# Half of a convolution as TensorE matmuls, and two thirds of the weights quantized ahead of the state scans

**Trace summary.** One profiled execution on the slowest core, in us unless ns is written; L12 is line 12 of the kernel. 1 busy time (PEld: TensorE's weight loads), 2 busy tenths in 40 slices (PEclk: granted clock), 3 DMA queues, 4 the chain that ended last, 5 costly groups with the idle time before them and its releaser, 6 DMA issues.

```text
span 88.9 us, 1791 instructions; the slowest of 8 cores (88.2 to 88.9 us)
## 1 busy us (share of the span) xinstructions
PE 76.4 (86%) x642; PEld 63.5 (71%) x642; DVE 65.0 (73%) x150; ACT 51.7 (58%) x117; POOL 54.5 (61%) x71
## 2 busy tenths in 40 slices
PE   2999999999989779395899999999799968869940
PEld 2999887556857657274779998879599955469930
DVE  2465479599994899694999999995388752799521
ACT  0922186858689459979979887787421131244030
POOL 6249994000999997999999999900024791362050
PEclk9999999999999999999999999999999999999999
DMA  1997000000242705391000000000000000000002
GB/s 26 178 250 174 3 0 0 7 6 5 71 162 59 149 31 210 82 155 36 4 7 0 0 0 0 0 7 0 0 0 0 0 0 0 0 11 0 0 0 59
DMA packets 3805, 3.76 MB, mean 42 GB/s; under 512 B 506, under 2 KB 2772, under 8 KB 3796
## 3 DMA queue, kind: packets, MB, share of 16 engines
q1 hardware_dynamic: 3236, 3.17, 15.6%
q10 hardware_dynamic: 560, 0.48, 2.2%
HBM read 3.50 MB, written 0.15 MB: 41 GB/s over the span
## 4 chain that ended last, share of the span: by engine, by line
PE 52%; DVE 17%; POOL 10%; ACT 9%; issue 8%; POOLq 1%; DVEq 0%; ACTq 0%
PE bank L506 29%; DVE hs L899 7%; PE bank L590 6%; ACT bank L422 4%; PE bank L549 2%; PE bank L540 2%; ACT E L414 2%; PE bank L532 2%; POOL sc L347 2%; ACT hc L430 2%; POOL rs L342 2%; POOL sc L356 2%; POOL dB L321 1%; POOL E L219 1%; DVE E L219 1%
## 5 line engine op out<-in xcount | busy, mean ns | idle before, releaser
L506 PE MATMUL bank<-ident 128*128 128x128 f32 x204 | 29.9, 296 | 4.5 <-ACT hc L430 2.7
L506 PEld LDWEIGHTS bank<-ident 128*128 128x128 f32 x204 | 25.5, 153 | 8.2 <-ACT hc L430 4.6
L899 DVE TENSOR_TENSOR_SCAN hs<-bank,h0T,dB 128x256 f32<-128x256 f32 x32 | 21.8, 732 | 0.6 <-ACT bank L422 0.5
L321 POOL TENSOR_TENSOR dB<-du,Bbc 128x512 f32<-128x512 f32 x16 | 20.2, 1274 | 0.1
L422 ACT ACTIVATE bank<-delta,negA 128x256 f32<-128x256 f32 x32 | 13.9, 475 | 4.3 <-DVE hs L899 4.3
L219 POOL TENSOR_TENSOR E<-E,duT 128x512 f32<-128x512 f32 x8 | 10.2, 1271 | 0.7 <-ACT E L414 0.6
L506 PE MATMUL bank<-ident,hs 128*128 128x128 f32 x64 | 9.7, 274 | 0.6 <-DVE hs L899 0.6
L414 ACT ACTIVATE E<-bank 128x512 f32<-128x512 f32 x16 | 9.0, 596 | 2.1 <-PE bank L590 2.1
L506 PE MATMUL bank<-ident,hc 128*128 128x128 f32 x64 | 9.4, 273 | 0.0
L430 ACT ACTIVATE hc<-bank,Ct 128x256 f32<-128x256 f32 x21 | 8.8, 469 | 0.8 <-PE bank L506 0.8
L590 PE MATMUL bank<-diagA,rest 64*128 64x256 f32 x64 | 8.6, 399 | 0.3 <-ACT E L414 0.3
(11 more groups left out here) (156 smaller groups left out, 119.9 us busy)
## 6 DMA issues: line engine op xcount, KB each, us to landing
Bbc<-b_rows SPq DMA_DIRECT2D x7, 256.0 KB, 4.9
head<-in_head ACTq DMA_DIRECT2D x1, 320.0 KB, 5.1
Bbc<-b_rows SPq DMA_DIRECT2D x2, 128.0 KB, 4.6
wraw<-in_w_down SPq DMA_DIRECT2D x1, 176.0 KB, 4.4
xs<-in_x SPq DMA_DIRECT2D x1, 128.0 KB, 2.4
xs<-in_x ACTq DMA_DIRECT2D x1, 128.0 KB, 4.0
wraw<-in_w_gate SPq DMA_DIRECT2D x1, 128.0 KB, 4.0
wraw<-in_w_up SPq DMA_DIRECT2D x1, 128.0 KB, 3.9
```

The lines of the kernel that those rows point to most:

```text
L321: nc.gpsimd.tensor_tensor(dB[:, state % HR], du1[:, :, :], row, ALU.mult).then_inc(S["dB_ready"], 1)
L506: return nc.tensor.matmul(out, src, ident[0:m, 0:m], start=start, stop=stop, is_transpose=True)
L899: nc.vector.tensor_tensor_scan(hs[:, state % HSR, dt], bank[DECAY[state % 2]][:, dt * W:(dt + 1) * W], dB[:, state % HR, dt], h0T[:, q, dt ...
```

**Starting point.**

| | before |
|---|---|
| time, median of 3 runs (lowest to highest) | 90.73 us (90.73 to 91.0) |
| time of the profiled execution | 90.74 us |
| its span, slowest core (all cores) | 88.9 us (88.2 to 88.9) |
| granted TensorE clock, mean of each core | 0.990 to 1.000 |
| busy: TensorE, VectorE, ScalarE, GpSimd | 76.4, 65.0, 51.7, 54.5 us |
| stages of the span: up to the first scan, scans, rest | 0 to 29.3, 29.3 to 60.8, 60.8 to 88.9 us |
| share of the chain that ended last: TensorE, VectorE, GpSimd, ScalarE | 52%, 17%, 10%, 9% |

**Task.**

```
x: (4, 512, 128)                               # d_model 128, d_inner 256, d_state 16, 4 taps
h  = layernorm(layernorm(x)); h = h + (h @ sq_w + sq_b)
xs, z = split(h @ in_proj_w)                   # 256 channels each
u  = silu(causal_depthwise_conv(xs, conv_w, 4 taps) + conv_b)
dt, B, C = split(u @ x_proj_w);  delta = softplus(dt @ dt_w + dt_b)
state = exp(delta*A) * state + delta*B*u       # scanned over the tokens, for 16 states
y  = sum_n state*C + u*D;  y = (y * silu(z)) @ out_proj_w
y  = y * (y @ srw_w + srw_b);  x = x + layernorm(h0 + res_scale*y)
# feed-forward, both factors of every product in blocks of 16 along the contracted axis:
scale = max(max|block|/6, 1e-12);  q = nearest_of(0,.5,1,1.5,2,3,4,6)(|block/scale|)*sign*scale
g = silu(q(xn) @ q(w_gate).T) * (q(xn) @ q(w_up).T);  x = x + layernorm(q(g) @ q(w_down).T)
```

**Change tried.** The second half (`dt` 1) of the second chunk's convolution becomes four matmuls with weights of one tap each, accumulated in one bank. These weights are made in the kernel: TensorE transposes the input projection's block, GpSimd spreads the taps on a diagonal, TensorE multiplies, ScalarE copies both results out. VectorE and ScalarE no longer compute that half's taps. The gate and up weights are scaled, divided and rounded ahead of the scans, with lifts kept in a buffer of their own; the down weights' scales move from before the scans to state 3. One copy moves from ScalarE to VectorE. The first decays go between the sixth and the seventh exponential, `end_states(0)` ahead of `exponents(4)`. Numbers of filling transposes are changed.

```diff
-FILL = (30, 4, 6, 14, 4, 4)
+FILL = (25, 4, 6, 14, 4, 4)
-WARM = (56, 12, 4, 14, 14)
+WARM = (56, 2, 4, 14, 2, 4)
...
 # GpSimd, ahead of the product diagA
+            nc.gpsimd.tensor_tensor(diagT[:, :, :], ident[:, :].unsqueeze(1).broadcast_to([P, TAPS, P]),
+                                    taps[:, 1].unsqueeze(2).broadcast_to([P, TAPS, P]), ALU.mult).then_inc(S["diagT_ready"], 1)
...
 # GpSimd, right after diagA
+            quotients(0)
+            quotients(1)
...
-            pool.wait_ge(S["wx_scaled"], 1)
-            for s in range(3):
-                nc.gpsimd.tensor_tensor(blocks(wraw[:, PART[s]]), blocks(wraw[:, PART[s]]), spread(recip_w[:, PBLK[s]]),
-                                        ALU.mult).then_inc(S["wx_ready"], 1)
+            pool.wait_ge(S["du1_ready"], 1)
+            requantized(0)
+            requantized(1)
...
-                if s in (6, 8, 10):
...
+                if s == 4:
+                    quotients(2)
+                if s == 10:
+                    requantized(2)
...
 # ScalarE
+            act.wait_ge(S["inwT_ready"], 1)
+            nc.scalar.activation(inwT[:, :], bank[BANK["inwT"]][:, 0:P], ACT.Copy).then_inc(S["inwT_read"], 1)
+            act.wait_ge(S["tapped"], 1)
+            nc.scalar.activation(inwk.rearrange("p k d -> p (k d)"), bank[BANK["inwk"]][:, :], ACT.Copy).then_inc(S["inwk_ready"], 1)
...
-            for c in range(C):
-                for dt in range(DT):
-                    newest_tap(c, dt)
+            def lifted(part):
+                act.wait_ge(S["wx_ready"], part + 1)
+                nc.scalar.activation(lifts[:, PART[part]], wraw[:, PART[part]], ACT.Abs, scale=MAGIC).then_inc(S["wM_ready"], 1)
+            newest_tap(0, 0)
+            newest_tap(0, 1)
+            newest_tap(1, 0)
+            lifted(0)
+            lifted(1)
             convolved(0, 0)
             convolved(0, 1)
+            act.wait_ge(S["conv_ready"], 1)
+            nc.scalar.activation(u[:, 1, chunk(1)], bank[BANK["xin", 1, 1]][:, 0:W], ACT.Silu,
+                                 bias=convb[:, 1:2]).then_inc(S["u_ready"], 1)
             act.wait_ge(S["z_ready"], 1)
             nc.scalar.activation(flat(zs), bank[BANK["z"]][:, :], ACT.Silu).then_inc(S["zs_ready"], 1)
-            act.wait_ge(S["xp_ready"], 1)
-            act.wait_ge(S["ones_row"], 1)
-            nc.scalar.activation(xdbl[0:NX, chunk(0)], bank[BANK["xp", 0]][0:NX, 0:W], ACT.Copy).then_inc(dtB[0], 1)
             convolved(1, 0)
-            convolved(1, 1)
...
-            for b in range(EARLY):
+            for b in range(EARLY - 2):
                 grown(b)
...
             decayed(0)
+            grown(EARLY - 2)
+            grown(EARLY - 1)
             decayed(1)
...
-                if s in (2, 4, 8):
-                    part = (2, 4, 8).index(s)
...
+                if s == 8:
+                    act.wait_ge(S["wx_ready"], 3)
...
 # TensorE
             squeezed(0)
+            transposed(bank[BANK["inwT"]][:, 0:P], inw[:, P:DI]).then_inc(S["inwT_ready"], 1)
             squeezed(1)
-            warm(Y, FILL[2])
+            nc.tensor.matmul(bank[BANK["inwk"]][:, :], inwT[:, :], diagT.rearrange("p k d -> p (k d)"), start=True,
+                             stop=True).then_inc(S["tapped"], 1)
             projected(0, 0)
             projected(0, 1)
             projected(1, 0)
-            projected(1, 1)
+            pe.wait_ge(S["inwk_ready"], 1)
+            for lag in range(TAPS):
+                last = nc.tensor.matmul(bank[BANK["xin", 1, 1]][:, 0:W], inwk[:, HALO - lag], hT[:, W - lag:L - lag],
+                                        start=(lag == 0), stop=(lag == HALO))
+            last.then_inc(S["conv_ready"], 1)
...
-            warm(Y, FILL[3])
             x_projected(0)
...
             pe.wait_ge(S["E_ready"], 4)
+            pe.wait_ge(S["C_ready"], 1)
             exponents(3)
+            end_states(0)
             pe.wait_ge(S["E_ready"], 6)
             exponents(4)
-            end_states(0)
...
             warm(Y, WARM[4])
             pe.wait_ge(S["sc2T_read"], C)
             for j in range(C):
+                if j == 1:
+                    warm(Y, WARM[5])
                 pe.wait_ge(S["low2_ready"], j + 1)
...
 # VectorE
+            dve.wait_ge(S["wg_in"], 16 * 2)
+            block_scales(0)
             dve.wait_ge(S["sq_ready"], 1)
...
+            dve.wait_ge(S["wu_in"], 16 * 2)
+            block_scales(1)
-            older_taps(0)
-            older_taps(1)
+            older_taps(0, (0, 1))
+            older_taps(1, (0,))
+            dve.wait_ge(S["xp_ready"], 1)
+            dve.wait_ge(S["ones_row"], 1)
+            nc.vector.tensor_copy(xdbl[0:NX, chunk(0)], bank[BANK["xp", 0]][0:NX, 0:W]).then_inc(dtB[0], 1)
...
+            dve.wait_ge(S["wM_ready"], 1)
+            raised(0, lifts[:, PART[0]])
+            lowered(0, lifts[:, PART[0]])
...
+            dve.wait_ge(S["wM_ready"], 2)
+            raised(1, lifts[:, PART[1]])
...
-            link(nc.vector.tensor_reduce(amax_w[:, PBLK[2]], blocks(wraw[:, PART[2]]), AX.X, ALU.max,
-                                         apply_absolute_value=True))
-            link(nc.vector.tensor_scalar(recip_w[:, :], amax_w[:, :], NUDGE / 6.0, LEAST * NUDGE, ALU.mult, ALU.max))
-            nc.vector.reciprocal(recip_w[:, :], recip_w[:, :]).then_inc(S["wx_scaled"], 1)
-            nc.vector.tensor_scalar(sc_w[:, :], amax_w[:, :], 1.0 / 6.0, LEAST, ALU.mult, ALU.max)
+            lowered(1, lifts[:, PART[1]])
...
-                if state in (3, 5, 9):
...
+                if state == 3:
+                    dve.wait_ge(S["wd_in"], 16)
+                    block_scales(2)
+                if state == 9:
+                    dve.wait_ge(S["wM_ready"], 3)
+                    raised(2, bank[BANK["wM"]][:, 0:PART[2].stop - PART[2].start])
+                    lowered(2, bank[BANK["wM"]][:, 0:PART[2].stop - PART[2].start])
```

More of the change, by code:

```diff
@@ L89, in program @@
         carried = sb("carried", [P, 3])
+        diagT = sb("diagT", [P, TAPS, P])
+        inwT = sb("inwT", [P, P])
+        inwk = sb("inwk", [P, TAPS, P])
         mix = sb("mix", [P, DT * NX + DM])
@@ L107, in program @@
         halves = sb("halves", [P, 4])
+        floors = sb("floors", [P, 2])
         var5 = sb("var5", [P, C])
@@ L111, in program @@
         wt = sb("wt", [P, WW])
+        lifts = sb("lifts", [P, 2 * NF * DM])
         amax_w, recip_w, sc_w = sb("amax_w", [P, WB]), sb("recip_w", [P, WB]), sb("sc_w", [P, WB])
@@ L159, in program @@
         amax2, recip2, sc2 = sb("amax2", [P, C, HB]), sb("recip2", [P, C, HB]), sb("sc2", [P, C, F])
-        names = ("cols_in head_in mix_in outw_in row_in dtw_in w_in out_done const_ready times_ready centre_ready epsr_ready ones_row rest_zeroed mask_zeroed "
+        names = ("cols_in head_in mix_in outw_in row_in dtw_in wg_in wu_in wd_in out_done const_ready times_ready floors_ready centre_ready epsr_ready ones_row rest_zeroed mask_zeroed "
                  "a_exp a_ready mask_ready diagA_ready diag_ready link_v link_g mv1 rs1 rs1_kept hn_ready hnT_ready "
-                 "h1T_ready carried_ready sq_ready hT_ready xin_ready tap_ready acc_step u_ready xp_ready "
+                 "h1T_ready carried_ready sq_ready hT_ready diagT_ready inwT_ready inwT_read tapped inwk_ready xin_ready tap_ready conv_ready acc_step u_ready xp_ready "
                  "bt_ready bt_read cp_ready C_ready dp_ready b_out "
@@ L167, in program @@
                  "dA_ready dB_ready scan_done hT2_ready hc_act hc_vec hc_used "
-                 "wx_scaled wx_ready wM_ready wr_ready wq_ready wT_ready wT_read "
+                 "wx_scaled wx_ready wM_ready wh_ready wr_ready wq_ready wT_ready wT_read "
                  "yg_ready oT_ready oTe_ready oc_ready outsr_ready ot_ready y2s_ready y3_ready r_ready "
@@ L201, in gbank @@
             early = b < EARLY and (b // 2) % 2 == 1
+            if b == EARLY - 2:
+                return TURNED[0]
             return (4 if early else 2) + b % 2
@@ L232, in _ @@
                 sp.dma_start(wraw[:, o:o + (NF - 1) * DM].rearrange("p (i d) -> p i d", d=DM),
-                             w[0:full, :].rearrange("(i p) d -> p i d", p=P)).then_inc(S["w_in"], 16)
-                sp.dma_start(wraw[0:F - full, o + (NF - 1) * DM:o + NF * DM], w[full:F, :]).then_inc(S["w_in"], 16)
-            sp.dma_start(wraw[:, 2 * NF * DM:], w_down).then_inc(S["w_in"], 16)
+                             w[0:full, :].rearrange("(i p) d -> p i d", p=P)).then_inc(S[("wg_in", "wu_in")[s]], 16)
+                sp.dma_start(wraw[0:F - full, o + (NF - 1) * DM:o + NF * DM], w[full:F, :]).then_inc(S[("wg_in", "wu_in")[s]], 16)
+            sp.dma_start(wraw[:, 2 * NF * DM:], w_down).then_inc(S["wd_in"], 16)
             sp.dma_start(outw, mix_d[:, DT * NX + DM:].rearrange("p (k n) -> p k n", n=DM)).then_inc(S["outw_in"], 16)
@@ L267, in _ @@
```

(87 more changed lines are left out.)

**Estimate beforehand.** It took each step behind the scans to wait for the one before, and GpSimd as nearly full in the scans. 90.73 - 1.65 - 1.0 gave about 88.1 us, stated as 88.2; range 87.3 to 89.5 us.

**Outcome.** The edit cost 2.1% of the run time.

The changed kernel takes 92.78 us (median of 4 runs, 92.66 to 99.38) against 90.77 us in the same comparison, a ratio of 1.0212 with a 95% interval of 1.0186 to 1.0237: slower by about 1.9 us, where 88.2 us was forecast.

The account below looks back on a forecast made before the run.

Parts of the forecast that it names:

- I expect the step sizes and the B rows about 0.5 us later: Ahead of the scans: net delay of about 0.5 us, with fewer vector taps and activations absorbing part of GpSimd's added work.
- near 15.2 us instead of 13.87: Ahead of the scans: ScalarE lifts both GpSimd quotients before it convolves, so its convolution starts near 15.2 us, not 13.87.
- With decays and start state pulled ahead, 1.0 us sooner: First scan, which waited for its decays and began at 29.30 us: 1.0 us sooner, the 0.5 us delay included.
- The end of the scans 1.0 us earlier: In the scans: roundings leave VectorE, block scales come in, GpSimd is moved less; end 1.0 us earlier in all.
- The down weights' block scales, put at 1.2 us: In the scans: block scales of about 1.2 us are added to VectorE.
- Behind the scans 1.65 us back: Behind the scans, every step waits for the one before: shorter filler queues give back 0.95 and about 0.7, together 1.65 us.
- Fewer filling transposes ahead of the first feed-forward product, 0.95 forecast: Behind the scans: the rounded input's transposes queue behind two fillers instead of twelve, giving back about 0.95 us.
- Fewer ahead of the down projection: Later behind the scans: twelve of fourteen fillers fewer remove 1.4 us of TensorE's queue, counted as about 0.7 us.
- Of which at most that idle time counts: Of 1.4 us of queue removed, at most VectorE's 0.84 us idle time for transposes counts, about 0.7 us.
- The strongest way to the other side: ScalarE waits longer for GpSimd, softplus onward 2 us later, clock falls behind the scans: about 91.2 us; chance of slower 0.05.

**Why the prediction was wrong.**

The main cause: the change puts a small VectorE operation, the reciprocal's argument for the gate weights' blocks (24 columns), ahead of `hT`, the input of all projections, and it reads two tensors from SBUF while GpSimd works on its 3.62 us diagonal product. It took 3.29 us instead of 0.18 and ended with that product. With the second operand, a lower bound, moved to PSUM in this operation and its three like (for reciprocals and scales of the gate and up weights), the kernel takes 0.9907 times the time before instead of 1.0212, 2.8 us less; with one such operation added to the kernel before, nothing else, it takes 1.0358 times the time before, 3.2 us more. The Trainium skill states this in SBUF — State Buffer, section SBUF: two separate sides: VectorE and GpSimd share a pair of ports as "an exclusive lock, not a bandwidth split", held for the whole instruction by whichever starts first, and a VectorE operation with two SBUF inputs needs it against a GpSimd operation that reads SBUF. The traces of these operations agree, with 3.29 us beside the product against 0.18 alone. The kernel before had the same diagonal product from 8.16 to 11.78 us, but the VectorE operations beside it that make `hT` read PSUM and one SBUF tensor, and took 0.49 and 0.48 us.

Point by point, as the prediction put it:

- "I expect the step sizes and the B rows about 0.5 us later". This is the step that failed: the new VectorE operations ahead of `hT` were left out of it. The forecast followed GpSimd to ScalarE's lifts (the first operation of the rounding) and never asked what VectorE would meet on the way to `hT`. On the core that ended last `hT` came at 13.73 us instead of 9.52, and on the mean of the cores the copy that sends the B rows started at 22.19 us instead of 18.35: 3.8 us later, not 0.5. With both waits ahead of `hT` removed (the bounds in PSUM, GpSimd's product for the tap diagonal later) it starts at 18.84: 0.49 later, so without the missing operation the size was right.
- The lifts delay the convolution, "near 15.2 us instead of 13.87", so by 1.3 us: on the mean of the cores the convolution's first activation came at 17.60 us instead of 13.59. With both waits removed it came at 14.45, 0.9 us later than before. The mechanism is real and somewhat smaller than forecast.
- "With decays and start state pulled ahead, 1.0 us sooner": the first scan came 1.1 to 3.95 us later. With both waits removed it comes at 28.19 us on the mean of the cores instead of 29.02, 0.8 sooner.
- The end of the scans 1.0 us earlier: the scans themselves took 32.64 us instead of 33.36 on most cores, but ended later. With both waits removed they end at 61.47 us on the mean instead of 62.38, 0.9 sooner. That this is near the forecast says little of its terms, two of which were larger than it had them. The down weights' block scales, put at 1.2 us, took 2.1 in the changed kernel, and 2.9 on the slowest core with both waits removed: two of their operations met GpSimd products as well (0.43 and 0.99 us; with 24 columns instead of 22 the same lines take 0.18 and 0.12 alone). And once the start was early GpSimd waited up to 2.55 us for the DMA of the B rows.
- Behind the scans 1.65 us back: 1.06 came. Fewer filling transposes ahead of the first feed-forward product, 0.95 forecast, gave 0.81. Fewer ahead of the down projection gave the 0.68 that was forecast as 0.7. But 0.44 us was lost again behind that. The timeline shows four new fillers, 0.6 us long, between the two sets of transposes that feed the down projection, and it starts that much later behind `hqT`, its input; no run tried them alone, so this cause is read from the timeline and not shown. "Of which at most that idle time counts" saw the wait that went and not the one that came.
- The strongest way to the other side named a granted clock lost behind the scans and a late ScalarE. A clock loss did come, but ahead of the scans: on the slowest core TensorE idled 2.13 us for `hT`, the granted clock fell from full speed (2.4 GHz) to half for part of the time, 0.59 on the mean from 15 to 18 us, and its first scan came at 33.05 us where most others had it near 31.5. With sixteen fillers in that idle time the kernel took 91.48 us: about 1.2 us of the outcome is this clock, lost because of the wait.

So of the forecast gain of 2.5 us, about 1.5 (90.69 to 89.23 us) is there once both waits ahead of `hT` are gone. What separates 89.23 from 88.2 is only partly measured. 0.6 us lies behind the scans. In the scans the two operations of the down weights' scales still waited (1.25 and 0.99 us on the slowest core), and that core had the longest scans, 34.37 us against 33.28 on the mean, with a wait of GpSimd of 2.55 us for the B rows. No run isolated these two.

**What to carry to other kernels.**

When work is moved into an engine's idle time, ask not only whether it fits but what the neighbour runs at that moment. Here a VectorE operation with two SBUF inputs that started beside a long GpSimd product of two tensors lasted until that product ended, though it had 24 columns. A PSUM operand took the wait away (3.29 us to 0.18), and so did moving the GpSimd product for the other wait, that of a float32 subtraction and scaling from SBUF to SBUF (1.34 us to 0.60). Look in the timeline for a short operation that ends together with a GpSimd one.

When fillers are cut, look at the next wait as well: what follows the released operation may queue behind the fillers that were put elsewhere.

**What the runs showed of the hardware.**

- Which VectorE operations waited. With the bounds in PSUM, beside GpSimd's product from 9.49 to 13.11 us, a maximum over SBUF (0.55 us), a reciprocal within SBUF (0.30 us) and a combination of one PSUM and one SBUF tensor (0.18 us) ran at full speed; with the bounds in SBUF the same combination took 3.29 us beside the same product. `hn`, a subtraction and scaling with one SBUF tensor and two columns as scalars, took 1.34 us instead of 0.60 for two. The Trainium skill, VectorE: DVE Perf Modes, section Mode 2×_2P — use both read ports for one tensor, has such a `tensor_scalar` from SBUF to SBUF read its one tensor through both ports; the wait of `hn` fits that.
- Which GpSimd operations held them up. All that did were products of two tensors of 512 columns or more. A GpSimd operation on one tensor and constants (352 columns, 1.40 us) did not: a VectorE product of two SBUF tensors that started 0.49 us behind it took 0.52 to 0.53 us, on every core before and after the change. GpSimd's power of a single column (0.56 us) did not either: beside it a VectorE combination of two SBUF tensors took 0.35 us, as it did alone. Both read SBUF. By the condition of the Trainium skill, SBUF — State Buffer, section SBUF: two separate sides (a GpSimd operation that reads SBUF), they would have blocked too; these rows show otherwise, and the measurement decides. What sets the two kinds apart no run tried.
- TensorE's idle times for `hn` and `hT` (0.4 to 2.1 us each) were followed by a lower granted clock on some cores and by none on others of the same run. In the changed kernel, behind 1.08 and 1.24 us of idle time for `hn`, one core had 0.50 from 9 to 12 us; with the bounds in PSUM, behind 1.03 and 1.24 us, another had 1.00. Behind 2.13 to 2.14 us for `hT` the slowest core had 0.59 from 15 to 18 us, and two others 1.00. Where the loss fell into a stretch that waited anyway it cost nothing: from `hT` to the first scan one core with 0.50 from 9 to 12 us and one with 1.00 both took 17.75 us. In the projections it cost about 1.5 us of the slowest of eight cores, which sets the time.
